# Moving weight sums, token sums and the last token tile in a fused attention and feed-forward kernel

## The edit

The first pair's weights are loaded at piece 14, not 20, and its sums (`weight_sums(0, 8)`) are called at pieces 22 and 24, not 27 and 29. The second pair's sums (`weight_sums(0, 9)`) go from pieces 31 and 32 to 32 alone, both halves together, where nothing else is left of the row terms. The four token sums go from pieces 19, 21, 23 and 25 to 20, 21, 22 and 23. The retrieval, the update and the row terms of the last token tile (15) come half a piece earlier than before.

```diff
-        for t in range(4 * ch, 4 * ch + 4):
-            put_at(n, 1, lambda t=t: retr_item(t))
-            put_at(n + 1, 1, lambda t=t: x1_op(t))
-            put_at(n + 2, 0, lambda t=t: (sqx_op(t), ln2_pre(t), ln2_post(t), c2_small(t)))
-            n += 2
+        for i in range(4):
+            t, at_ = 4 * ch + i, 2 * n + 1 + 4 * i - (ch == 3 and i == 3)
+            put_at(at_ // 2, at_ % 2, lambda t=t: retr_item(t))
+            put_at((at_ + 2) // 2, at_ % 2, lambda t=t: x1_op(t))
+            put_at((at_ + 3) // 2, (at_ + 3) % 2, lambda t=t: (sqx_op(t), ln2_pre(t), ln2_post(t), c2_small(t)))
+        n += 8
...
-    put_at(20, 1, lambda: load_pair(0, 8, tk["gp"]))
+    put_at(14, 1, lambda: load_pair(0, 8, tk["gp"]))
...
-        put_at(19 + 2 * i, 1, lambda i=i: token_sums(0, i, [gone(j) for j in range(4)]))
-    put_at(27, 0, lambda: weight_sums(0, 8, gone(4), gone(5), ms=(0,)))
-    put_at(29, 0, lambda: weight_sums(0, 8, gone(4), gone(5), ms=(1,)))
-    put_at(31, 0, lambda: weight_sums(0, 9, gone(5), gone(6), ms=(0,)))
-    put_at(32, 0, lambda: weight_sums(0, 9, gone(5), gone(6), ms=(1,)))
+        put_at(20 + i, 1, lambda i=i: token_sums(0, i, [gone(j) for j in range(4)]))
+    put_at(22, 0, lambda: weight_sums(0, 8, gone(4), gone(5), ms=(0,)))
+    put_at(24, 0, lambda: weight_sums(0, 8, gone(4), gone(5), ms=(1,)))
+    put_at(32, 0, lambda: weight_sums(0, 9, gone(5), gone(6)))
```

## The program it belongs to

```python
def attn(x, bind_key, unbind_key, gate, decay):
    bound = circ_conv(x, bind_key)
    d = sigmoid(decay)
    decay_matrix = where(causal, d ** maximum(diff, 0.0), 0.0)
    hologram = einsum('ts,bsd->btd', decay_matrix, bound)
    return x + gate * circ_corr(hologram, unbind_key)

def ffn(x, w_gate, w_up, w_down):                # int weights / 127
    h = silu(einsum('bsd,hd->bsh', x, wg)) * einsum('bsd,hd->bsh', x, wu)
    return einsum('bsh,dh->bsd', h, wd)

x = x + layernorm(attn(layernorm(x), ...))
x = x + layernorm(ffn(layernorm(x), ...))
```

## The kernel as it stood

| what | before |
|---|---|
| time, median of 3 runs (lowest to highest) | 580.81 us (580.57 to 581.0) |
| profiled execution: its time, span of its slowest core | 580.27 us, 578.7 us |
| spans of the 8 cores | 575.4 to 578.7 us |
| PE busy | 555.0 us (96%) |
| DVE, ACT, POOL busy | 360.1 (62%), 186.2 (32%), 306.7 us (53%) |
| PE in the chain that ended last | 81% |
| mean granted TensorE clock, by core | 0.993 to 0.998 |
| one weight sum instruction, mean | 1.34 us |

### One profiled run, no edit

How to read it: one execution, slowest core, us unless ns; L and a number is a source line. 1 busy time by engine, 2 the same in 40 slices (tenths; PEclk the granted TensorE clock), 3 DMA queues, 4 the chain that set the end, 5 groups by cost and what they waited for, 6 DMA issues and landing times.

```text
span 578.7 us, 8543 instructions; the slowest of 8 cores (575.4 to 578.7 us)
## 1 busy us (share of the span) xinstructions
PE 555.0 (96%) x2676; PEld 252.6 (44%) x2676; DVE 360.1 (62%) x563; ACT 186.2 (32%) x259; POOL 306.7 (53%) x464
## 2 busy tenths in 40 slices
PE   8789999999999879999999999999999999999994
PEld 3444444444444334444444444444444444444442
DVE  4887747676757468863243368898998887223222
ACT  3566751144223333332332332333333232001010
POOL 2677773356417889500111679989999970001010
PEclk9999999999999989999999999999999999999998
DMA  7986517389799434336017823444555400000101
GB/s 210 327 202 153 177 29 119 54 130 139 117 170 136 71 60 78 70 94 234 36 44 174 139 79 74 74 74 74 89 105 98 74 1 1 36 38 37 74 36 72
DMA packets 16508, 57.90 MB, mean 100 GB/s; under 512 B 2000, under 2 KB 3408, under 8 KB 15696
## 3 DMA queue, kind: packets, MB, share of 16 engines
q0 software_dynamic: 8544, 31.46, 33.2%
q1 hardware_dynamic: 7632, 25.84, 12.6%
q10 hardware_dynamic: 288, 0.07, 0.1%
HBM read 76.23 MB, written 12.58 MB: 153 GB/s over the span
## 4 chain that ended last, share of the span: by engine, by line
PE 81%; POOL 5%; issue 5%; DVE 4%; DMA 3%; ACT 1%; SPq 0%; DVEq 0%; POOLq 0%; ACTq 0%
PE pc L915 11%; PE pa L915 11%; PE pb L637 9%; PE pa L637 9%; PE pc L637 9%; PE pa L530 8%; PE pb L530 8%; PE pb L915 7%; PE psc L637 5%; DMA x<-xin 3%; PE pc L388 2%; POOL r L264 1%; PE pc L314 1%; PE pt L480 1%; DVE u L644 1%
## 5 line engine op out<-in xcount | busy, mean ns | idle before, releaser
L259 POOL TENSOR_SCALAR r<-mv 128x1 f32<-128x1 f32 x32 | 6.7, 210 | 177.9 <-DVE mv L928 160.6
L915 PE MATMUL pa<-wd,h 128*128 128x512 f16 x276 | 61.5, 379 | 0.0
L915 PE MATMUL pc<-wd,h 128*128 128x512 f16 x276 | 61.5, 379 | 0.0
L530 PE MATMUL pa<-x2t,wgu 128*128 128x512 f16 x256 | 58.7, 379 | 1.0 <-ACT sil L538 0.8
L530 PE MATMUL pb<-x2t,wgu 128*128 128x512 f16 x256 | 58.8, 379 | 0.0
L936 DVE SCALAR_TENSOR_TENSOR x<-v,gf,x 128x1024 f32<-128x1024 f32 (+1 forms) x17 | 22.4, 1323 | 40.4 <-ACT v L934 40.4
L264 POOL TENSOR_TENSOR r<-r,nhf 128x1 f32<-128x1 f32 x64 | 37.4, 584 | 9.5
L644 DVE SCALAR_TENSOR_TENSOR u<-pa,u 128x512 f32<-128x512 f32 x52 | 35.0, 685 | 11.4 <-PE pa L637 8.4
L915 PE MATMUL pb<-wd,h 128*128 128x512 f16 x184 | 41.0, 379 | 0.0
L915 PEld LDWEIGHTS pc<-wd,h 128*128 128x128 f16 x276 | 26.8, 98 | 32.0 <-issue 0.4
L915 PEld LDWEIGHTS pa<-wd,h 128*128 128x128 f16 x276 | 26.9, 98 | 31.9
(11 more groups left out here) (219 smaller groups left out, 1019.2 us busy)
## 6 DMA issues: line engine op xcount, KB each, us to landing
wp<-wgu POOLq DMA_DIRECT2D x22, 512.0 KB, 8.2
x<-xin SPq DMA_DIRECT2D x16, 512.0 KB, 8.4
wgu<-wgu POOLq DMA_DIRECT2D x16, 512.0 KB, 7.9
out<-x SPq DMA_DIRECT2D x15, 512.0 KB, 2.6
wd<-wdt POOLq DMA_DIRECT2D x6, 1024.0 KB, 13.7
xsp<-x SPq DMA_DIRECT2D x8, 512.0 KB, 4.1
wa<-wgu POOLq DMA_DIRECT2D x8, 512.0 KB, 9.4
x<-xsp SPq DMA_DIRECT2D x8, 512.0 KB, 9.3
```

What stands on the lines that cost most here:

```text
L530: tok = P.put("tensor", lambda e_, d=d: e_.matmul(ten[:, 512 * half:512 * half + 512], WGU[s][:, 1024 * half + 128 * d:1024 * half + 128 * ...
L915: tok = P.put("tensor", lambda e_, fc=fc, e=e: e_.matmul(pair[:, 512 * fc:512 * fc + 512], (H, HB)[hf][e][:, 128 * tl:128 * tl + 128], WD[ ...
```

## Expected

TensorE was taken to bound the stretch; winning 1.43 + 3.21 us of gaps and the slow groups' excess, 6.2 us in all, less 0.7 us given back, gave 580.8 - 6.2 + 0.7 = 575.3 us, range 573.6 to 578.4 us.

## Measured

Run time went down by 1.1%.

| | before | after |
|---|---|---|
| median (lowest to highest), 4 runs each | 580.9 us (580.57 to 581.21) | 574.5 us (574.34 to 574.91) |
| ratio, 95% interval | | 0.9891 (0.9874 to 0.9908) |
| profiled execution: time, slowest span | 580.27 us, 578.7 us (core 0) | 574.91 us, 573.4 us (core 1) |
| spans of the 8 cores | 575.4 to 578.7 us | 571.1 to 573.4 us |

The account below looks back on a forecast made before the run.

Parts of the forecast that it names:

- The main cause: First pair's sums on GpSimd, about 11 us, delayed row terms; moved into idle time, nearly all 6.2 us can be won.
- the head start of the last tile: Last token tile half a piece earlier: its update was to come ahead of the last products; no separate size given.
- 1.43 + 3.21 us of waits: TensorE entering the first pair: idle for the retrieval bank, then a VectorE partial sum; both to be nearly all won.
- slow groups: Two TensorE groups behind the 3.21 us gap, taking 1.86 and 1.78 us where a group otherwise takes 1.02.
- 0.7 us given back: Second pair's sums start only after the last row term, about 202 us, ending near 213 us; allowed 0.5 to 1 us.
- its way to a slower kernel: VectorE falls behind in scan pieces, retrieval starts late, late second-pair sums open a gap; near 582 us, slower chance 0.05.

## Afterwards

### Why the prediction was right

**The main cause, moving the first pair's weight sums out from between the row terms, was named and is shown.** GpSimd works in order, and before the change it did 5.4 us of bulk sums twice between the row terms of the last token tiles (from 182.02 and from 193.11 us). VectorE waited 2.80 and 2.97 us for those terms, and TensorE 1.43 and 3.2 us for what VectorE had queued behind them. With the first pair's sums (and their load) moved alone, the kernel took 572.96 us, 0.9879 of before (0.9862 to 0.9896); the whole change gives 0.9891. With both pairs' sums put back and all else of the change kept, it took 581.81 us. So neither the places of the token sums nor the head start of the last tile, nor the earlier load, makes the gain. Moving the first pair's sums alone gives as much as the whole change, so its other parts together cost about as much as they bring.

**The sum was right in size, by terms that partly offset.** The prediction counted 1.43 + 3.21 us of waits and 1.6 us of slow groups, 6.2 us in all, and 0.7 us given back: 575.3 us, against 574.5 us measured. The trace gives back the terms: on core 0 the stretch from the first pair to the down products shrank from 54.6 us to 49.1 us, of which 3.2 us is the wait, 1.6 us the slow groups and 0.4 us a short wait for a partial sum that also went. The 1.43 us at the entry were won too, and lost again some 31 us earlier. That covers the 5.4 us between the two profiled executions (580.27 and 574.91 us); the medians lie 6.4 us apart, and the traces don't show where the last microsecond comes from.

**The slow groups counted in full, though they hit three cores of eight.** Behind the same 3.2 us wait the granted clock fell on cores 0, 6 and 7 (0.69 on core 0 in the 5.5 us from 206.5 us) and stayed at 1.00 on core 2. Those three cores took 54.6 us for the stretch, the other five 53.0 us, and those three had the longest spans, 578.0 to 578.7 us against at most 577.3 us. Since the metric is the slowest core, taking the wait away paid their price as well. The prediction used the rows of the slowest core, which is the one the metric counts, without asking whether the others paid too: its sum holds for that core, and on five cores 1.6 us of it wasn't there.

**The step that failed is the place of what is given back.** The prediction expected to lose 0.5 to 1 us from the second pair's sums, which start after the last row term. In the changed kernel those sums end at 214.1 us, just ahead of the group that reads them (214.78 us), and no wait follows. It shows only where the last tile has no head start, as 0.4 us. What was given back instead is what the prediction named as its way to a slower kernel: VectorE falls behind in the scan pieces. Token sums that run beside the weight sums take 1.2 to 1.3 us an instruction, and 0.42 us without them; the last scan eviction comes late, and the first retrieval waits 1.6 to 1.8 us on every core. With the token sums put back alone, the wait is gone and the kernel took 573.02 us, 1.5 us less. With the token sums in their new places and the weight sums in their old ones there is no wait either, so it is the neighbour that costs, not the token sums' places by themselves.

The Trainium skill's page "SBUF — State Buffer", section "Who interferes with whom", says that a VectorE instruction with two inputs in SBUF contends with a GpSimd instruction that reads SBUF, and one with at most one such input, outside the 2-port modes, does not. The trace agrees: the token sums, with two inputs in SBUF, went from 0.42 to 1.2 us or more, while the scan evictions, whose second tensor is in PSUM, kept 0.74 us in the same stretch. The same section of the Trainium skill calls the contention "an exclusive lock". Read so, each side would wait for the other in turn. The runs fit that for VectorE: four token sums took as long as the four weight sums beside them, 5.1 us each from 154 us on. GpSimd paid less than a token sum's own 0.42 us, since a weight sum grew from 1.15 to 1.33 us at most; no run shows why.

**The head start of the last tile was given the wrong task.** The prediction had it bring the last update ahead of the last products and so help to close the waits at the entry to the pairs. The update still started at 199.58 us, behind the first group of the first pair (199.06 us), and with the last tile alone put back in its old place those waits don't return; the kernel then took 576.16 us, 1.7 us more, of which 1.0 us is seen on every core between the first pair and the down products, 0.4 us of it as the wait for the second pair's sums and 0.4 us as a wait for a partial sum. The other 0.7 us isn't explained by what the eight cores share. Where the weight sums are in their old places the head start seems to do harm: with both pairs' sums put back the last tile's square stood ahead of the first pair's first copy on ScalarE, and TensorE waited 5.9 us where it had waited 3.2 us. That is read from the order of the instructions; no run has the head start alone.

### What to carry to other kernels

When a short scalar chain and bulk work share an in-order engine, look for the idle stretch on that engine ahead of the chain and move the bulk work there: here that was worth 1.2%, though the engine was busy only half of the time. Before placing bulk work in another engine's idle time, look at what its neighbour does at that moment and where its operands lie. With a metric of the slowest core, read the wait on all cores: here the price of a wait included a clock that fell on some of them.

### What was not expected of the hardware

- The clock's answer to one and the same wait differs by core. In the kernel before, a wait of 3.2 us on TensorE came with half the clock for a while on three cores of eight, which lost 1.6 us by it, and left the full clock on five; waits of 1.4 to 1.8 us came with a slower clock on none, and one of 5.9 us (in the kernel with the weight sums put back) on all eight. All of this is from one execution of each kernel.
- VectorE and GpSimd, both reading two tensors from SBUF, don't share evenly: 128x512 f16 subtractions on VectorE went from 0.42 to about 1.25 us, close to the 1.3 us that a GpSimd instruction took beside them, while that one had lost 0.2 us at most. With VectorE's longer update of 128x1024 f32 both lost: it took 2.0 us in place of 1.28 us, and the GpSimd sum beside it 1.95 us in place of 1.15 us.
